# A four-layer hybrid network on one core: the scan's product with C moved between the next state's scans, GpSimd widening the neighbourhood's inverses, layer 2's maxima product over all array rows

**Trace summary.** The page is one execution under the profiler, slowest core; times in us unless marked ns, Lnnn a source line. Parts: engine busy times, 40 slices in busy tenths (PEclk is TensorE's granted clock), DMA queues, the critical chain, the costliest instruction groups (busy, mean ns, idle before and its releaser), DMA issues. The chain is left out here.

```text
span 7373.7 us, 96720 instructions
## 1 busy us (share of the span) xinstructions
PE 6172.5 (84%) x30519; PEld 3518.0 (48%) x30519; DVE 5401.8 (73%) x9730; ACT 3541.5 (48%) x6184; POOL 1695.8 (23%) x1370
## 2 busy tenths in 40 slices
PE   5989566666767689898767999999995699999998
PEld 4767322222222256564323333333332278888886
DVE  6878667776777656564667888888883358888887
ACT  4757443333333333334022666666663345555554
POOL 1111134443444334344010000000001032233321
PEclk9999877778777799999886999999998799999999
DMA  2000001111111000000002000000002423222221
GB/s 43 2 9 2 13 32 46 47 45 50 46 46 46 36 1 1 1 1 4 0 26 99 18 17 23 25 24 24 25 7 78 119 55 59 53 53 55 58 54 47
DMA packets 152849, 255.42 MB, mean 35 GB/s; under 512 B 41564, under 2 KB 121412, under 8 KB 141156
## 3 DMA queue, kind: packets, MB, share of 16 engines
q1 hardware_dynamic: 152404, 249.91, 12.8%
HBM read 208.62 MB, written 40.70 MB: 34 GB/s over the span
## 5 line engine op out<-in xcount | busy, mean ns | idle before, releaser
L618 DVE TENSOR_REDUCE l3s_part_max<-l3s_max_ps 128x1 f32<-128x512 f32 (+3 forms) x2304 | 1349.8, 640 | 256.0 <-PE l3s_max_ps L540 184.1
L597 ACT ACTIVATE l3s_weights<-l3s_exp_ps 128x1024 f32<-128x1024 f32 (+3 forms) x1152 | 1035.9, 952 | 661.5 <-PE l3s_exp_ps L519 403.2
L1634 ACT ACTIVATE lf_w<-lf_w_ps 128x512 fp32r<-128x512 f32 x1024 | 654.3, 645 | 623.9 <-PE lf_w_ps L1575 601.0
L1667 DVE TENSOR_TENSOR lf_w<-lf_w_ps,lf_w 128x512 fp32r<-128x512 f32 x1024 | 700.0, 685 | 234.5 <-ACT lf_w L1634 234.3
L540 PE MATMUL l3s_max_ps<-l3s_k,l3s_q 48*128 48x512 f32 (+3 forms) x2304 | 743.3, 473 | 92.2 <-DVE l3s_part_max L618 36.0
L2413 DVE TENSOR_TENSOR_SCAN ss_h<-ss_decay_ps,ss_state,ss_drive 128x512 f32<-128x512 f32 x512 | 639.0, 1272 | 222.3 <-ACT ss_decay_ps L2308 200.5
L2352 POOL TENSOR_TENSOR ss_drive<-ss_dx,ss_b_row 128x1024 f32<-128x1024 f32 x256 | 603.0, 2358 | 772.0 <-DVE ss_h L2413 770.8
L1575 PE MATMUL lf_w_ps<-lf_toep,lf_u 128*128 128x512 f32 x3072 | 756.8, 395 | 10.2 <-POOL lf_toep L1557 8.9
L1593 PE MATMUL lf_y_ps<-lf_w,stu_nk 128*128 128x512 f32 x3072 | 741.8, 390 | 0.0
L540 PEld LDWEIGHTS l3s_max_ps<-l3s_k,l3s_q 48*128 48x128 f32 x2304 | 322.3, 190 | 751.9 <-DVE l3s_part_max L618 633.2
L2247 PE MATMUL ss_y_ps<-ss_hc,ident 128*128 128x512 f32 x1024 | 651.5, 771 | 0.0
(11 more groups left out here) (353 smaller groups left out, 9753.0 us busy)
## 6 DMA issues: line engine op xcount, KB each, us to landing
ss_b_row<-ss_rows_dram SPq DMA_DIRECT2D x68, 1024.0 KB, 4.6
stu_toep_raw<-stu_spectra SPq DMA_DIRECT2D x256, 260.0 KB, 5.0
l_qk<-l3p_part SPq DMA_DIRECT2D x8, 2048.0 KB, 10.1
l3s_q<-l_qk SPq DMA_DIRECT2D x64, 128.0 KB
l3s_k<-l_qk SPq DMA_DIRECT2D x64, 128.0 KB
l_ctx<-l3s_out SPq DMA_DIRECT2D x256, 32.0 KB
stu_u_freq<-sf_u_hat SPq DMA_DIRECT2D x64, 128.0 KB, 2.4
lf_u_raw<-stu_u_freq SPq DMA_DIRECT2D x64, 128.0 KB, 5.5
```

What stands on the lines that cost most here:

```text
L597: act.activation(weights[:, e % PW_RING, :, q0:CH], exp_ps[:, e % E_RING, :, q0:CH], ACT.Exp, scale=scale)\
L618: dve.tensor_reduce(part_max[:, u, t, ck:ck + 1], max_ps[:, g % M_RING, 0:width], AX, ALU.max).then_inc(reduced, 1)
L1634: act.activation(w[0][:, G % WB, :, b, :, par], w_of(n), ACT.Copy).then_inc(high, 1)
L1667: dve.tensor_tensor(w[1][:, G % WB, :, b, :, par], w_of(n), w[0][:, G % WB, :, b, :, par].bitcast(F32), ALU.subtract)\
```

**Timings so far.**

| what | value |
|---|---|
| time, median of two runs | 7371.92 us |
| the profiled execution: its own time, its span | 7375.5 us, 7373.7 us |
| share of the span: PE, DVE, ACT, POOL | 84%, 73%, 48%, 23% |
| mean granted TensorE clock of the execution | 0.905 |

**Reference program.**

```python
x = x + neighbourhood_attention(_gn(x))      # * layer 0: 7x7 windows, 4 heads of 32 channels, two layers
x = x + mamba(_gn(x))                        # * layer 1: selective scan over 4096 tokens
t = t + causal_attention(_ln_t(t))           # * layer 2: 4096 tokens, one head of 128
t = t + experts(_ln_t(t)); t = t + attention_8_heads(_ln_t(t)); t = t + spectral_filters(_ln_t(t))
```

```python
# layer 0, per pixel and head: softmax over the 49 keys of its window
attn = softmax(q . k + bias); out = attn . v          # then a projection
# layer 1: 256 channels, 16 states per channel, one step per token
dA = exp(delta[..., None] * A)
dBu = delta[..., None] * B_ssm[:, :, None, :] * xc[..., None]
h = dA_t * h + dBu_t
y = einsum('bdn,bn->bd', h, C_t)
# layer 2
scores = q @ k.T / sqrt(T);  attn = softmax(scores with the causal mask);  context = attn @ v
```

**Patch.** In the scan, `weigh` of state n-1 now stands between the two scans of state n, the ring of `h` has three buffers, and the preparation steps stand at other slots and in smaller pieces. In the neighbourhood layer, VectorE inverts the four sums of a tile alone, GpSimd widens them to 32 columns each, and the copy of the fourth head's turned weights is ScalarE's. In layer 2 the product that adds the maxima runs over all 128 partitions of a tile that is zeroed once.

```diff
@@ attention_l2, causal_attention
+                dve.memset(minus_max[:, :], 0.0).then_inc(filled, 1)
-                mm = pe.matmul(bank[:, q0:CH], ones[96:99, :], minus_max[96:99, cols], start=False, stop=True, skip_group_check=True)
+                mm = pe.matmul(bank[:, q0:CH], ones[:, :], minus_max[:, cols], start=False, stop=True, skip_group_check=True)
@@ neighbourhood
+            def widen(t):
+                pool.wait_ge(inverted, t + 1)
+                need(pool, spread, t + 1 - RING)
+                pool.tensor_copy(wide[:, t % RING, :, :], recip[:, t % RING, :].unsqueeze(2).to_broadcast([P, NH0, D0]))\
+                    .then_inc(widened, 1)
...
+                if t:
+                    widen(t - 1)
+            widen(NT - 1)
...
             def turn_inverse(t):
-                pe.wait_ge(inverted, t + 1)
+                pe.wait_ge(widened, t + 1)
...
-                act.activation(prob_t[:, t % RING, h, :], t_ps[0:KC, h % 2, 0:NKC * P], ACT.Copy).then_inc(even_copied, 1)
+                act.activation(prob_t[:, t % RING, h, :], t_ps[0:KC, h % 2, 0:NKC * P], ACT.Copy).then_inc((even_copied, odd_copied)[h % 2], 1)
...
                     copy(t - 1, 2)
+                    copy(t - 1, 3)
...
             def invert(t):
                 dve.wait_ge(p_ready, (t + 1) * NH0)
-                need(dve, spread, t + 1 - RING)
-                dve.reciprocal(recip[:, t % RING, :, :], total[:, t % RING, :].unsqueeze(2).to_broadcast([P, NH0, D0]))\
+                need(dve, widened, t + 1 - RING)
+                dve.reciprocal(recip[:, t % RING, :], total[:, t % RING, :])\
                    .then_inc(inverted, 1)
...
-                if 1 <= t <= NT:
-                    copy(t - 1, 3)
@@ scan
-A_RING, U_RING, H_RING, HC_RING, B_RING, B_GROUP = 3, 2, 2, 2, 2, 4
-TAIL_AT = 12
+A_RING, U_RING, H_RING, HC_RING, B_RING, B_GROUP = 3, 2, 3, 2, 2, 4
+TAIL_AT = 11
...
-            steps = [(1 + n * NCONV + TAP - tap, project_x(n, tap)) for n in range(NHF) for tap in range(TAP, -1, -1)]
-            steps += [(12, project_z(0)), (13, project_z(1)), (17, project_rows), (19, project_dt)]
+            steps = [(2 * n + (TAP - tap) // 2, project_x(n, tap)) for n in range(NHF) for tap in range(TAP, -1, -1)]
+            steps += [(6, project_z(0)), (7, project_z(1)), (12, project_rows), (17, project_dt)]
...
-            steps = [(10, parts_of_x), (14, tanh_of_z), (18, copy_rows), (20, magnitude), (22, log)]
+            steps = [(3, parts_of_x(0)), (5, parts_of_x(1)), (8, tanh_of_z(0)), (9, tanh_of_z(1)), (14, copy_rows),
+                     (19, magnitude(1)), (20, magnitude(0)), (21, decayed_magnitude), (23, log)]
...
-            steps = [(12, make_x), (15, make_gate), (19, low_rows), (22, round_off), (23, log_error), (24, add_error), (25, make_delta)]
+            steps = [(7, make_x), (11, make_gate), (16, low_rows), (23, round_off), (24, log_error), (25, add_error), (26, make_delta)]
...
                     dve.wait_ge(S["kept"], ch.unit(NST, n + 1))
+                    if n == 0:
+                        dve.wait_ge(S["weighed"], ch.unit(NST, 1))
...
                     scan(ch, n, 0)
                     run(steps, rnd, 2 * n)
+                    if n:
+                        weigh(ch, n - 1)
                     scan(ch, n, 1)
                     if n == 0 and ch.u == 1:
                         finish(ch.before())
-                    weigh(ch, n)
                     run(steps, rnd, 2 * n + 1)
+                weigh(ch, NST - 1)
```

More of the change, by code:

```diff
@@ L1756, in neighbourhood @@
         prob_t = m.sb(f"{tag}_prob_t", [KC, RING, NH0, NKC * P])
-        total, recip = m.sb(f"{tag}_total", [P, RING, NH0]), m.sb(f"{tag}_recip", [P, RING, NH0, D0])
+        total, recip = m.sb(f"{tag}_total", [P, RING, NH0]), m.sb(f"{tag}_recip", [P, RING, NH0])
+        wide = m.sb(f"{tag}_wide", [P, RING, NH0, D0])
         inv_t, shift = m.sb(f"{tag}_inv_t", [P, P]), m.sb(f"{tag}_shift", [P, 1])
@@ L1762, in neighbourhood @@
         names = ("raw_loaded", "v_made", "p_made", "taken", "k_ready", "k_copied", "qv_ready", "qv_copied", "s_ready",
-                 "s_read", "p_ready", "inverted", "spread", "spread_copied", "turned", "even_copied", "odd_copied", "o_ready",
+                 "s_read", "p_ready", "inverted", "widened", "spread", "spread_copied", "turned", "even_copied", "odd_copied", "o_ready",
                  "mean_made", "y_ready", "y_copied", "shift_ready", "shift_made")
         (raw_loaded, v_made, p_made, taken, k_ready, k_copied, qv_ready, qv_copied, s_ready, s_read, p_ready, inverted,
-         spread, spread_copied, turned, even_copied, odd_copied, o_ready, mean_made, y_ready, y_copied, shift_ready, shift_made) = (
+         widened, spread, spread_copied, turned, even_copied, odd_copied, o_ready, mean_made, y_ready, y_copied, shift_ready, shift_made) = (
             m.sem(f"{tag}_{n}") for n in names)
@@ L1857, in turn_inverse @@
             def turn_inverse(t):
-                pe.wait_ge(inverted, t + 1)
+                pe.wait_ge(widened, t + 1)
                 need(pe, spread_copied, t)
                 need(pe, s_read, min(t + 3, NT) * NH0)
-                pe.matmul(s_ps[:, 1, 384:CH], recip[:, t % RING, :, :].rearrange("p h d -> p (h d)"), k["ident"][:, :],
+                pe.matmul(s_ps[:, 1, 384:CH], wide[:, t % RING, :, :].rearrange("p h d -> p (h d)"), k["ident"][:, :],
                           start=True, stop=True, skip_group_check=True).then_inc(spread, 1)
@@ L2031, in mamba_l1 @@
         one = m.sb("mb_one", [P, 1])
-        pick = m.sb("mb_pick", [LOW + NROW, 2 * NST, P], F32R)
+        pick = m.sb("mb_pick", [LOW + NROW, NST, P], F32R)
         dbl = m.sb("mb_dbl", [LOW + NROW, 2, CH], F32R)
@@ L2065, in _ @@
                 dve.wait_ge(loaded, 176)
-                dve.tensor_copy(pick[:, :, :], wide[:, :, :]).then_inc(step, 1)
+                dve.tensor_copy(pick[:, :, :], wide[:, NST:2 * NST, :]).then_inc(step, 1)
                 for tap in range(NCONV):
@@ L2213, in project_dt @@
                     pe.matmul(g_ps[:, n, :], w_dt[:, n * P:(n + 1) * P], rows[0:DTR, :], start=True, stop=True).then_inc(S["dt_ready"], 1)
-            steps = [(1 + n * NCONV + TAP - tap, project_x(n, tap)) for n in range(NHF) for tap in range(TAP, -1, -1)]
-            steps += [(12, project_z(0)), (13, project_z(1)), (17, project_rows), (19, project_dt)]
+            steps = [(2 * n + (TAP - tap) // 2, project_x(n, tap)) for n in range(NHF) for tap in range(TAP, -1, -1)]
+            steps += [(6, project_z(0)), (7, project_z(1)), (12, project_rows), (17, project_dt)]
             def spread_c(ch, n):
                 pe.wait_ge(S["weighed"], ch.unit(NST, n + 1))
-                pe.matmul(c_ps[:, :], pick[:, NST + n % NST, :], dbl[:, (ch.buf + n // NST) % 2, :], start=True, stop=True)\
+                pe.matmul(c_ps[:, :], pick[:, n % NST, :], dbl[:, (ch.buf + n // NST) % 2, :], start=True, stop=True)\
                     .then_inc(S["c_ready"], 1)
@@ L2266, in _, with parts_of_x, step @@
             act.wait_ge(S["halved"], 1)
-            def parts_of_x(rnd):
-                act.wait_ge(S["x_made"], rnd.round(1, 1))
-                for n in range(NHF):
+            def parts_of_x(n):
+                def step(rnd):
+                    if n == 0:
+                        act.wait_ge(S["x_made"], rnd.round(1, 1))
                     act.wait_ge(S["x_ready"], rnd.round(2, n + 1))
@@ L2274, in parts_of_x, with tanh_of_z, step @@
                        .then_inc(S["x_read"], 1)
-            def tanh_of_z(rnd):
-                act.wait_ge(S["z_made"], rnd.round(1, 1))
-                for n in range(NHF):
+                return step
+            def tanh_of_z(n):
+                def step(rnd):
+                    if n == 0:
+                        act.wait_ge(S["z_made"], rnd.round(1, 1))
                     act.wait_ge(S["z_ready"], rnd.round(2, n + 1))
                     act.activation(tanh_z[:, n, :], g_ps[:, n, :], ACT.Tanh, scale=0.5).then_inc(S["z_read"], 1)
+                return step
             def copy_rows(rnd):
@@ L2286, in copy_rows, with magnitude, step @@
                 act.activation(rows[:, :], g_ps[0:NROW, 0, :], ACT.Copy).then_inc(S["rows_copied"], 1)
-            def magnitude(rnd):
-                for n in (1, 0):
+            def magnitude(n):
+                def step(rnd):
                     act.wait_ge(S["dt_ready"], rnd.round(2, 2 - n))
@@ L2292, in magnitude, with decayed_magnitude @@
                     act.activation(relu[:, n, :], g_ps[:, n, :], ACT.Relu, bias=cols[:, n, 5:6]).then_inc(S["relued"], 1)
+                return step
+            def decayed_magnitude(rnd):
                 act.wait_ge(S["mag_done"], rnd.round(2, 2))
@@ L2327, in body @@
                         run(steps, rnd, s)
-                    if ch.u == 1 and n == TAIL_AT + NHF:
+                    if ch.u == 1 and n == TAIL_AT + NHF + 1:
                         tail(ch.before())
```

**Outcome.** Change in run time: -2.7%.

The changed kernel takes 7175.68 us (median of two runs, 7174.38 to 7176.97) against 7371.92 us: a ratio of 0.9734, 95% interval 0.9692 to 0.9776, about 196 us less. The gain falls into three stages. Their times are read from the first and last starts that the view of single tiles gives; each stretch between and behind them kept its time to within 6 us.

The account below looks back on a forecast made before the run. The prediction took the scan, some 1,480 us, to be bound by VectorE's program. Gains of 165 us in the scan, 25 in the neighbourhood layer and none in layer 2 summed to 190 us, giving 7180 us, range 7090 to 7270.

Parts of the forecast that it names:

- the sum of 190 us: Whole kernel: forecast gain, from 165 us in the scan, 25 in the neighbourhood layer and nothing in layer 2.
- three wrong terms: Forecast gains by stage: scan 165 us, neighbourhood layer 25 us, layer 2 nothing to within 15 us.
- Scan, the product with C: Scan: moving the product behind the next state's first scan removes some 95 of 103 us of VectorE's waiting.
- Scan, the late decays: Scan: preparation in pieces of one or two operations lets three decay banks cover 110 of 200 us of waits.
- Scan, TensorE as the later engine: Scan: four instead of two convolution taps per state ahead of `spread_c` sometimes make TensorE later; 40 us charged.
- The strongest way to the other side: Scan: TensorE becomes the limit, takes back all the gain and 60 us more, kernel near 7430 us; no separate chance.
- Neighbourhood: Neighbourhood layer: VectorE loses most of a 0.94 us inverse and a copy, TensorE then sets the pace; 25 us gained.
- the bound of 29 us: Neighbourhood layer: most that can come back, 128 times TensorE's 0.23 us idle ahead of the scores.
- Layer 2: Layer 2's maxima product: same columns and clock already 0.97, so no gain, to within 15 us.

**Why the time came out as predicted though the terms did not.**

The prediction was 7180 us and the kernel took 7175.68, but that the sum of 190 us fits is luck, as three wrong terms cancel: the scan was to gain 165 us and gained 78.4, the neighbourhood layer 25 and gained 45.4, layer 2 nothing and gained 69.1. The measured outcome has no single cause; it is these three gains. In the scan the product with C stopped waiting (96 us), of which later decays took a part back; in the neighbourhood layer the inverse became short; in layer 2 a product on three rows became one on all 128.

**Scan, the product with C: right.** It was to lose about 95 us of waiting for the scan just ahead of it; its waits fell from 103.0 to 6.8 us. A state without a stall went from 3.98 to 3.48 us, which is 128 us over 256 states: the wait of 0.39 us, and 0.11 more by which the operations now follow each other more closely.

**Scan, the late decays: the step that failed.** Of 200 us of waits for ScalarE's decays, 110 were to go, because the preparation stood in smaller pieces at other slots. They rose by 51 us instead; 128 less 51 is 77 us, about the 78.4 that the stage gained. The long stalls were put down to ScalarE's work on a block of preparation between two decays, from rows that show VectorE alone. ScalarE's timeline of the kernel before, ahead of the 5.38 us stall, shows mostly something else:

```profile
1839.08 0.68 ACT L2308 ACTIVATE ss_decay_ps<-ss_delta,mb_a 128x512 f32<-128x512 f32 x1
1845.21 0.69 ACT L2291 ACTIVATE ss_mag<-ss_g_ps,mb_cols 128x512 f32<-128x512 f32 x1 [5.45 <-PE ss_g_ps L2213]
...
1849.01 0.69 ACT L2308 ACTIVATE ss_decay_ps<-ss_delta,mb_a 128x512 f32<-128x512 f32 x1
```

ScalarE stands idle for 5.45 us at the first step of the block, waiting for a result of TensorE, and only then takes 3.8 us for the block. Over the stage it stood idle for 373.6 us ahead of such steps; smaller pieces shorten the block, not this wait.

The new slots by themselves do what was expected of them, and more: with them, but the product with C in its old place, the waits were 66.5 us and the stage 1392.2 us, 118 us below the kernel before. What was overlooked is that the two edits are not independent. TensorE's program stands at the spreading of the next row of C until the product with C is done, and the preparation of the next chunk stands behind that. Moving the product one scan later makes all of TensorE's steps later; ScalarE's program comes to the step that reads them, waits (6.01 us in one place), and the next decays wait behind it in program order. So the moved product was worth nothing measurable with the slots of before (2.9 us) and cost 39.8 us with those of the change. With ScalarE's steps two to four slots later than in the change, and those of the others two or three later, it was worth 61.9 us, the decay waits were 29.9 us, and the kernel took 7053.48 us, a ratio of 0.9557 to the kernel before. That the order of the steps, not ScalarE's work, held the decays is thereby shown: the operations are the same, and ScalarE was as busy (578.92 us with the change, 586.24 with the later steps). The stage's granted clock rose along with it, from 0.82 to 0.87, and its share of the gain stays open.

**Scan, TensorE as the later engine: right in kind, wrong in place.** 40 us were charged for four taps of the convolution ahead of the spreading of C. VectorE's direct wait for that spreading nearly vanished (7.0 us before, at most 0.5 after); TensorE's lateness reached it through ScalarE. The strongest way to the other side, TensorE taking back the whole gain, did not come about.

**Neighbourhood: right mechanism, term too small.** TensorE does set the pace now, and a plain tile lost 0.28 us where 0.23 were read as its idle time; over 128 tiles that alone is 36 us, above the bound of 29 us that one tile's idle time gave. Left out were the tiles in which VectorE also builds a bias table: they took mostly 6.2 to 6.8 us and now take some 5.4 to 5.5, which adds the rest. TensorE's idle time ahead of the scores, summed over all tiles, would have given a better bound: it was 46.0 us before and is 7.5 now. The copy given to ScalarE is worth nothing: with it back on VectorE the stage took 711.3 us (713.6 with the change), the kernel 7176.18. What is left as the cause is the inverse of four columns instead of 128 (0.17 us instead of 0.94).

**Layer 2: wrong.** Nothing was counted, since the product has the same columns and the clock was already at 0.97. Both are so, and the product is as long as it was. What was missed is its neighbours: with three rows, or 32, the weight load of the next product starts only 0.31 to 0.32 us after the product has started; with all 128 rows it starts with it. A key block takes 1.61 us instead of 1.90. With the product on 32 rows and all else as changed, the stage was back at 811.5 us and the kernel at 7248.15, which makes this part of the change the cause of 68 us. The Trainium skill, TensorEngine Tiling (Array Packing), says under Key Properties that changing the tiling mode drains TensorE. The trace agrees in what follows, a next load that starts only 0.31 to 0.32 us into a product of 0.38 to 0.39 us; the mode itself stands in no record.

**What to carry to other kernels.**

When an operation moves in one engine's program, list the engines whose programs wait for it, and move the steps that read their results later, too: here the same edit was worth 2.9, -39.8 or 61.9 us by where these steps stood. Before a stall is put down to an engine's work, look at what that engine was doing: here it was idle for 5.45 us of the gap between two decays and worked for 3.8. A small product on a part of the array between full products is priced by what it does to the weight loads around it (0.29 us a block here), not by its columns. And a prediction that meets the total should still be held against each stage: this one hit within 5 us with a scan that was 87 us off.

**What the runs showed of the hardware that was not expected.**

A bfloat16 product with ones of 3 or 32 rows among products of 128 rows cost 0.29 us for each of its 512-column blocks, though by its own row it lasts 0.38 to 0.39 us with 3, 32 or 128 rows.

One operation of VectorE on 128x1024 float32, the step that makes x, had a mean of 1.20 us in the scan before and after the change, and of 2.28 us when the preparation steps alone were put back at their slots of before. Where the timeline of that run has it at 2.41 us, it started 1.01 us into one of GpSimd's products of 2.34 us and ended 1.08 us behind that product's end. After the change one of GpSimd's products that started 0.17 us into the same step, of 1.20 us, took 3.25 us, where their median is 2.36.

In the scan, four sums took 3.37 us after TensorE had been idle for 4.10 us, and 1.88 us a few microseconds later. The view by windows gives the granted clock of the two stretches (busy us and counts of PE, PEld, DVE, ACT and POOL, then the clock): 0.60 in the first, between its levels of 1.2 and 2.4 GHz, and 1.00 in the second.

```profile
1797.00:1801.00 4.00, 3.77 (x6) 1.79 (x7) 4.00 (x5) 0.21 (x1) 2.35 (x1) 0.60 0.00 0
1805.00:1807.00 2.00, 1.53 (x4) 0.38 (x2) 0.50 (x1) 2.00 (x4) 0.00 (x0) 1.00 0.00 0
```
